# Delta attention on Trainium2: the end products of an iteration in columns of their own in the side bank, the query products moved up, and the scan steps spaced by half projections

## The chip, the cores and the metric

The kernel runs on the eight cores of one Trainium2 chip. Each core computes its share of the result from its own launch data, and no step waits for another core. The metric is the device time in microseconds of the slowest core. Every core has TensorE (PE in the rows; matmuls and weight loads), VectorE (DVE), ScalarE (ACT), GpSimd (POOL) and SyncE (SP), which here only issues transfers. Every engine works its own list in order and waits on semaphores; TensorE, ScalarE and VectorE reach the eight PSUM banks.

## The reference, cut to what matters

The kernel is a two-layer decoder with layer norms (linear attention, cross attention and a ternary feed-forward in layer 0; gated delta attention, retention and a gene feed-forward in layer 1). The change touches only the gated delta attention. With 16 heads of width 128, 4 sequences and 512 positions it is:

```python
mixed = silu(causal_conv4(x @ W_qkv)); q, k, v = split(mixed)
q = l2norm(q) * DK ** -0.5;  k = l2norm(k)
beta = sigmoid(x @ W_b);  g = -exp(A_log) * softplus(x @ W_a + dt_bias)
def step(S, inp):                      # over the 512 positions
    S = S * exp(g_t);  delta = (v_t - k_t @ S) * b_t
    S = S + outer(k_t, delta);  o_t = q_t @ S
o = rms_norm(o * silu(x @ W_z)) * norm_weight;  return o @ W_out
```

A core needs keys and values of all 512 positions, for the state, but only the last 64 positions of each sequence (OWN) as queries and outputs.

## The kernel before

`delta_attention` (L1119 on) solves the recurrence in chunks of 128 positions (C = 4). Its work is 32 "pairs": pair i is head i // 2 with two of the four sequences (the two streams s = 0, 1), so one head is an even and an odd pair. One loop over `it` runs 36 iterations. In iteration `it`, three pairs are in work at the same time: pair a = it is projected, pair n = it - 3 has its triangular inverse finished, and pair r = it - 4 goes through the scan over its four chunks. Each engine has one hand-written list of steps for an iteration, and that list alone sets its order.

**Projection of a** (TensorE L1400): K and V of both streams, 16 matmul steps (each of them two instructions in the trace), called in halves of two steps. ScalarE does the first tap of the convolution (`tap`, L1651) and a tanh (`tanh`, L1657), VectorE the three other taps (`conv_taps`, L1901) and the silu (`silu`, L1909). `turn_k` (L1410) and `turn_v` (L1425) transpose by TensorE, ScalarE copies the result out (`turned_k`, which also makes sums of squares; `turned_v` L1686). `gram` (L1417) forms K Kᵀ of each chunk; `scaled_gram` (L1919 to L1932) scales it into `n_t`.

**The inverse**: SyncE writes the 32x32 diagonal blocks of `n_t` to DRAM (`grams_of`, L1298), once for each pair. Behind the odd pair of a head it reads them back as rows of 64 blocks (`blocks_of`, L1307), GpSimd solves all of them in 31 steps (`solve`, L1833 and L1837), and SyncE writes the inverses out (`inverses_of`, L1315) and reads them into `u_both` (`inverse_of`, L1325). This happens once for each head, so once in two iterations. `turned_inverse` (VectorE L1944) then transposes them in the iteration where n is the head's even pair: pair a's blocks are made in odd iteration 2h + 1 and used in odd iteration 2h + 3. Two doublings follow: `off_left` (TensorE L1462), a copy by ScalarE, `off_both` (L1474, L1478), and on VectorE `double5`, `decayed_left` (L1964) and `double6` (L1970, L1972). `decays` (GpSimd L1815 makes `gm`, TensorE L1447 and L1449, ScalarE's `expo` L1693 makes `d_t`) supplies the decay factors of n in the whole of the side bank (`psum[7]`), one stream after the other.

**The scan of r**, for chunks c = 0 to 3: `weigh` (TensorE L1499), `weighted` (ScalarE L1706, L1709), `grow` (TensorE L1505), `carry` (VectorE L2009, L2011), `recall` (TensorE L1511), `remain` (VectorE L2003). Stream s has its own scan bank with a `first` and a `second` part of 128 columns.

**The end of an iteration**: `outputs` (TensorE L1519, L1521) writes the last two products of r into the same `first` and `second`, ScalarE scales one (`from_state`), VectorE adds them (`output`, L2017, the tile is part of `x_tok`). `queries` (TensorE L1488) writes the scores of n into columns 0 to 127 of the side bank, and VectorE's `end_invert` (L1979) makes `p_t` of them. In odd iterations `norms` (TensorE L1433) writes two columns of the same place, which is why it waits for `p_t`; `own_queries` or `own_gates` (L1528, L1538) use project bank 0. The first `weigh` of the next iteration waits for `output`, since it overwrites `second`.

Of the kernel before, what the change touches and what calls it, by code (L numbers as in the profile page):

```python
# [1118 lines left out]
def delta_attention(nc, A, x_tok, x_own, squares, columns, psum, later):  # L1119
# [14 lines left out]
    with ExitStack() as outer:  # L1134
# [9 lines left out]
        with ExitStack() as ctx:  # L1144
# [36 lines left out]
            p_t = [[sb(f"p_t{s}{d}", [P, OWN]) for d in range(2)] for s in range(S)]  # L1181
            rest, delta, state, rhs, o_state = (two(n, [P, P]) for n in ("rest", "delta", "state", "rhs", "o_state"))
# [7 lines left out]
            first, second = ([bank[:, n * P:(n + 1) * P] for bank in scan_bank] for n in range(2))  # L1190

# [4 lines left out]
            own_in, own_decay_in = sem("own_in"), sem("own_decay_in")  # L1196

            def staged(engine, stage, names):
# [4 lines left out]
            pe_side = staged("pe", "side", ["decay", "qk"])  # L1203
            pe_scan = staged("pe", "scan", ["w0", "grow0", "state_k1", "w1", "grow1", "state_k2", "w2", "grow2",
                                            "state_k3", "w3", "within", "state_q"])
            pe_query = Steps(sem("pe_query"), ["q", "z"])
            pe_norm_q, dve_norm_q = Steps(sem("pe_norm_q"), ["sums"]), Steps(sem("dve_norm_q"), ["sums"])
# [4 lines left out]
            act_side = staged("act", "side", ["decay"])  # L1212
            act_scan = staged("act", "scan", ["rest0", "rest1", "rest2", "delta", "o_state"])
            act_query = Steps(sem("act_query"), ["tap", "tanh", "square", "tanh_z"])
            act_output = Steps(sem("act_output"), ["square"])
# [3 lines left out]
            dve_invert = staged("dve", "invert", ["t5", "u5", "u_left", "u_right", "u_decay", "p_t"])  # L1219
            dve_scan = staged("dve", "scan", ["state0", "rhs1", "state1", "rhs2", "state2", "rhs3", "o"])  # L1220
            dve_query = Steps(sem("dve_query"), ["tap1", "tap2", "tap3", "silu", "z_gate"])
            pool_decay = staged("pool", "decay", ["gm"])
# [46 lines left out]
            def _(sp):  # L1269
# [60 lines left out]
                for b in range(B):  # L1330
                    sp.dma_start(own_decay[own_rows(b % S), b // S, :], decay[P - OWN:P, b * C + C - 1, :]) \
                        .then_inc(own_decay_in, 16)
# [19 lines left out]
            def _(pe):  # L1352
                for e in (pe_pre, *pe_project, *pe_turn, *pe_invert, *pe_side, *pe_scan, pe_query, pe_norm_q):
                    pe.sem_inc(*e.start())
# [73 lines left out]
                def norms(h):  # L1428

                    pe.wait_ge(*dve_invert[1].now(2 * h + 1 - SOLVED, "p_t"))  # L1430
                    pe.wait_ge(*act_query.now(h, "square"))
                    for t in range(OWN_TILES):
                        mm = pe.matmul(side_bank[:, t:t + 1], square_q[:, t * S:(t + 1) * S, :].rearrange("p b n -> p (b n)"),  # L1433
                                       squares[:, C_ONES, 0:1], start=True, stop=True)
                    mm.then_inc(*pe_norm_q.step("sums"))

                def decays(i, s):

                    pe.wait_ge(*pool_decay[s].now(i, "gm"))

                    if s:
                        pe.wait_ge(*act_side[0].now(i, "decay"))
                    else:
                        pe.wait_ge(*dve_invert[1].now(i - 1, "p_t"))

                        pe.wait_ge(*dve_norm_q.now(min((i + SOLVED) // 2, H) - 1, "sums"))
# [3 lines left out]
                        .then_inc(*pe_side[s].step("decay"))  # L1450
# [31 lines left out]
                def queries(i):  # L1482

                    pe.wait_ge(*act_side[1].now(i, "decay"))
                    pe.wait_ge(*dve_query.now(i // 2, "silu"))
                    for s in range(S):
                        h, b = at(i, s)
                        pe.matmul(side_bank[:, s * OWN:(s + 1) * OWN], keys(i, s, C - 1), q_own[h % HEADS][:, b, :],  # L1488
                                  start=True, stop=True).then_inc(*pe_side[s].step("qk"))

                def weigh(i, s, c):
# [22 lines left out]
                def outputs(i, s):  # L1514

                    h, b = at(i, s)
                    pe.wait_ge(*act_scan[s].now(i, "delta"))
# [25 lines left out]
                for it in range(PAIRS + SOLVED + 1):  # L1543
# [28 lines left out]
                    if has(a):  # L1572
                        turn_k(a, 0)
# [1204 lines left out]
```

## Time and profile before

| | us |
|---|---|
| median of 3 runs (lowest, highest) | 2424.02 (2415.43, 2427.38) |
| the profiled execution, whole | 2416.18 |
| its span (slowest core, core 3) | 2414.7 |
| span of the other cores | 2395.2 to 2408.0 |
| delta attention, from its first projection to its last output | 914 to 2240 |
| of the span, busy: PE, DVE, ACT, POOL | 1957.9, 1450.3, 1107.0, 869.7 |

The share of busy time is a mean over stages with different limits, so the stage itself has to be read: the waits of the stretch in which it runs evenly (1100 to 2100 us), then one pair of iterations in the timeline, engine by engine. A matmul's end is modelled, so distances between starts are safer than durations.

### The profile page before, as it was taken

Reading aid. Unit: us, or ns where it says so; the run is one execution under the profiler, and the core shown is the slowest. Engines: PE = TensorE matmul, PEld = TensorE weight load, DVE = VectorE, ACT = ScalarE, POOL = GpSimd, SP = SyncE. Lnnn points to the kernel's source line nnn. Section 1 sums busy time; section 2 is a strip of 40 time slices with the busy share of each in tenths; the row PEclk is TensorE's granted clock in tenths of the full one; section 3 lists DMA queues with packets and bytes.
Section 4 is the critical chain, followed back from the end, with each engine's and each line's share of the span. In section 5 each row is a group of like instructions: output and inputs, shape, how many; then the busy total and the mean of one; then the engine's idle time right before and its main releaser. Section 6 shows DMA issues by size and latency. Waiting matters only on the chain. (4 is left out here: it accounts for less than half of the span.)

```text
span 2414.7 us, 41633 instructions; the slowest of 8 cores (2395.2 to 2414.7 us)
## 1 busy us (share of the span) xinstructions
PE 1957.9 (81%) x11750; PEld 1165.6 (48%) x11750; DVE 1450.3 (60%) x2910; ACT 1107.0 (46%) x2644; POOL 869.7 (36%) x1240
## 2 busy tenths in 40 slices
PE   6999978876566657689898989898898989877784
PEld 2444434432233333355555656565555555555462
DVE  0555366775567755466676667676767667653225
ACT  1111147565566645455555545455555555542211
POOL 1110111110465540664456434654456445551000
PEclk9999989987778879989999999999999999995797
DMA  6000051110000000111101110111101110002800
GB/s 198 18 18 0 1 183 36 34 29 22 1 1 1 1 22 28 33 33 31 36 10 36 28 36 16 30 30 34 36 10 34 30 36 10 19 10 79 243 6 9
DMA packets 107598, 88.69 MB, mean 37 GB/s; under 512 B 76912, under 2 KB 86256, under 8 KB 104048
## 3 DMA queue, kind: packets, MB, share of 16 engines
q1 hardware_dynamic: 105648, 76.32, 11.5%
q10 hardware_dynamic: 1728, 9.71, 1.3%
q8 instruction: 103, 1.69, 0.3%
q14 instruction: 119, 0.97, 0.1%
HBM read 76.55 MB, written 8.91 MB: 35 GB/s over the span
## 5 line engine op out<-in xcount | busy, mean ns | idle before, releaser
L1400 PE MATMUL bank<-da_x_t,da_weights 128*128 128x512 f32 x1024 | 530.4, 645 | 8.3 <-DVE da_conv_q L1985 5.0
L1833 POOL TENSOR_TENSOR da_outer_product<-da_blocks_in,da_blocks_inv 64x31 f32<-64x31 f32 (+15 forms) x496 | 260.9, 526 | 262.3 <-DMA da_blocks_in<-da_grams 192.4
L1837 POOL TENSOR_TENSOR da_blocks_inv<-da_blocks_inv,da_outer_product 64x31 f32<-64x31 f32 (+15 forms) x496 | 273.6, 552 | 72.0 <-POOL da_outer_product L1833 1.3
L1400 PEld LDWEIGHTS bank<-da_x_t,da_weights 128*128 128x128 f32 x1024 | 187.5, 203 | 160.0 <-issue 158.0
L1815 POOL TENSOR_TENSOR da_gm<-squares,da_g_log 128x512 f32<-128x512 f32 x64 | 66.2, 1044 | 311.1 <-PE bank L1449 311.1
L1901 DVE SCALAR_TENSOR_TENSOR da_v_feat<-bank,da_taps,da_v_feat 128x511 f32<-128x511 f32 (+2 forms) x192 | 143.7, 749 | 51.6 <-ACT da_v_feat L1651 38.0
L1901 DVE SCALAR_TENSOR_TENSOR da_k_feat<-bank,da_taps,da_k_feat 128x511 f32<-128x511 f32 (+2 forms) x192 | 143.5, 747 | 27.5 <-ACT da_k_feat L1651 13.6
L852 PE MATMUL bank<-w_tern,tf_xq_t 128*128 128x352 bf16 x512 | 105.8, 368 | 38.6 <-DVE tf_h L1038 38.6
L529 ACT ACTIVATE xa_probs<-bank,xa_neg_max 128x512 f32<-128x512 f32 x128 | 87.0, 684 | 78.2 <-DVE xa_neg_max L613 75.5
L613 DVE TENSOR_REDUCE xa_neg_max<-bank 128x1 f32<-128x512 f32 x128 | 82.3, 685 | 63.8 <-PE bank L450 63.8
L1686 ACT ACTIVATE da_v_tok<-bank,da_root 128x128 f32<-128x128 f32 x256 | 73.2, 371 | 94.6 <-PE bank L1425 94.6
L429 POOL TENSOR_TENSOR x_tok<-x_tok,xa_mixed 128x512 f32<-128x512 f32 x16 | 20.3, 1268 | 229.4 <-DVE xa_mixed L634 229.4
L460 PE MATMUL bank<-squares,xa_probs 128*128 128x128 f32 x512 | 74.3, 289 | 34.9 <-DVE xa_probs_t L625 30.7
L460 PEld LDWEIGHTS bank<-squares,xa_probs 128*128 128x128 f32 x512 | 57.9, 147 | 91.3 <-issue 91.3
L1706 ACT ACTIVATE da_rest<-bank,da_scales 128x128 f32<-128x128 f32 x192 | 62.3, 362 | 78.1 <-PE bank L1499 76.3
L813 POOL TENSOR_SCALAR tf_h<-tf_h 128x1408 f32<-128x1408 f32 x16 | 79.0, 4936 | 51.7 <-ACT tf_h L945 51.1
L280 POOL TENSOR_TENSOR la_q_t<-la_q_relu,la_decay_row 128x512 f32<-128x512 f32 x16 | 20.7, 1302 | 208.2 <-ACT la_q_relu L239 93.3
L852 PEld LDWEIGHTS bank<-w_tern,tf_xq_t 128*128 128x128 bf16 x512 | 54.2, 111 | 86.0 <-issue 52.9
L2003 DVE SCALAR_TENSOR_TENSOR da_rhs<-bank,da_neg_decay,da_v_tok 128x128 f32<-128x128 f32 x192 | 59.4, 346 | 59.5 <-PE bank L1511 57.7
L450 PE MATMUL bank<-xa_ctx_tok,xa_x_scaled 64*128 64x512 f32 x256 | 82.9, 732 | 13.8 <-DMA xa_ctx_tok<-ctx_dram 11.0
L1505 PEld LDWEIGHTS bank<-da_rest,da_k_tok 128*128 128x128 f32 x384 | 61.4, 213 | 64.2 <-issue 63.7
L1505 PE MATMUL bank<-da_rest,da_k_tok 128*128 128x128 f32 x384 | 71.8, 314 | 22.2 <-ACT da_rest L1706 22.2
(342 smaller groups left out, 4345.8 us busy)
## 6 DMA issues: line engine op xcount, KB each, us to landing
da_weights<-qkvz_dram SPq DMA_DIRECT2D x16, 1024.0 KB, 5.1
raw<-gate_t_dram ACTq DMA_DIRECT2D x4, 1408.0 KB, 14.4
la_x_t<-x_t_dram SPq DMA_DIRECT2D x4, 1024.0 KB, 11.1
x_tok<-x_dram SPq DMA_DIRECT2D x1, 4096.0 KB, 29.2
xa_ctx_tok<-ctx_dram SPq DMA_DIRECT2D x16, 256.0 KB, 3.0
xa_ctx_t<-ctx_tiles_dram SPq DMA_DIRECT2D x16, 256.0 KB, 2.8
da_grams<-x_tok SPq DMA_DIRECT2D x128, 32.0 KB, 1.7
da_blocks_in<-da_grams SPq DMA_DIRECT2D x16, 256.0 KB, 3.6
```

What stands on the lines that cost most here:

```text
L450: mm = pe.matmul(score_bank(j, g)[:, :], x_scaled[t % 2][rows, j * P:(j + 1) * P], ctx_tok[t % 2][rows, :], start=True, stop=True)
L460: mm = pe.transpose(turn_bank[g][:, j * P:(j + 1) * P], probs[t % 2][:, g, j, n * P:(n + 1) * P], ident)
L529: act.activation(probs[t % 2][:, g, j, :], score_bank(j, g)[:, :], ACT.Exp, bias=neg_max[t % 2][:, j, g:g + 1], accum_out=total[t % 2][:, ...
L613: dve.tensor_reduce(neg_max[t % 2][:, j, g:g + 1], score_bank(j, g)[:, :], AX.X, ALU.max, negate=True) \
L813: pool.tensor_scalar(h[i % 2][s][:, :], h[i % 2][s][:, :], ROUND - 128.0, ROUND + 127.0, ALU.max, ALU.min) \
L852: mm = pe.matmul(psum[k % 2 * 2 + up][:, 0:CHUNK], xq_t[s][:, c, :], gate_w(c, up, k), start=c == 0, stop=c == KT - 1)
L1400: mm = pe.matmul(project_bank[s][:, :], weights[h % 2][:, c, K + n, :], x_t[:, c, b, :], start=c == 0, stop=c == KT - 1)
L1505: pe.matmul(first[s], k_tok[i % TOKENS][:, s, c, :], rest[s][:, :], start=True, stop=True) \
L1686: did = act.activation(v_tok[i % VALUES][:, s, c, :], turn_bank[:, c * P:(c + 1) * P], ACT.Copy, scale=root[i % 2][:, s, c:c + 1])
L1833: pool.tensor_tensor(product, blocks_in[:, 0:j, j:j + 1].to_broadcast(shape), blocks_inv[:, j:j + 1, j:Z0].to_broadcast(shape), ALU.mult) \
L1837: pool.tensor_tensor(blocks_inv[:, 0:j, j:Z0], blocks_inv[:, 0:j, j:Z0], product, ALU.subtract) \
L1901: dve.scalar_tensor_tensor(conv[:, k:SEQ], project_bank[s][:, 0:SEQ - k], taps[:, h, (K + n) * TAPS + 3 - k:(K + n) * TAPS + 4 - k], conv[ ...
```

## The change

**Banks.** The side bank's first 384 columns get names: `within` and `recalled` (the two last products of r, both streams in one tile, each stream on its own 64 rows) and `scores` (of n); `norm_sums` takes two columns behind them. `outputs`, `from_state` and `output` become one step each for both streams instead of one for each stream; `p_t` is one tile for both. The scan banks now hold only the scan.

**Waits.** The first `weigh` waits for `delta` of the pair before instead of for `output`. `norms` no longer waits for `p_t`. `outputs` waits for `expo` of the second stream of n, for `p_t` and for the output before. `decays` of stream 0 waits for `expo` of the last pair, `output`, `p_t` and the norms. `from_state` waits for the scores of n.

**TensorE's order.** A scan step now stands behind a half projection nearly everywhere. `turn_v` of the last pair's stream 1 moves behind the second `weigh`; `decays(n, 0)` moves up ahead of the second `grow`; `off_left(5)` moves ahead of the third `weigh` and `off_both(5)` ahead of the second `turn_k`; `own_queries`/`own_gates` go ahead of the last half projection (`products(1, 1, 2, 3)`) and of `off_both(6)`; `turn_v(a, 0)` goes from before the own products to the end.

**VectorE's order.** `conv_taps` of V, stream 0, moves behind `double5` and `remain(3)`; `decayed_left` moves ahead of `scaled_gram(a, 1)`; `turned_inverse` moves ahead of `remain(2)`; the query's taps go ahead of `double6`, its silu ahead of the last silu; `output` goes behind that silu. **ScalarE's order** follows; the sums of squares become a step of their own (`key_sums`).

```diff
@@ delta_attention
+            within, recalled, scores = (side_bank[:, n * P:(n + 1) * P] for n in range(3))
+            norm_sums = side_bank[:, 3 * P:3 * P + OWN_TILES]
+            query_bank = project_bank[0]
@@ norms
-                    pe.wait_ge(*dve_invert[1].now(2 * h + 1 - SOLVED, "p_t"))
                     pe.wait_ge(*act_query.now(h, "square"))
@@ decays
-                        pe.wait_ge(*dve_invert[1].now(i - 1, "p_t"))
-                        pe.wait_ge(*dve_norm_q.now(min((i + SOLVED) // 2, H) - 1, "sums"))
+                        pe.wait_ge(*act_side.now(i - 1, "decay1"))
+                        pe.wait_ge(*dve_output.now(i - 2, "o"))
+                        pe.wait_ge(*dve_scores.now(i - 1, "p_t"))
+                        pe.wait_ge(*dve_query.now(min((i + SOLVED) // 2, H) - 1, "norms"))
@@ weigh
-                        pe.wait_ge(*dve_scan[s].now(i - 1, "o"))
+                        pe.wait_ge(*act_scan[s].now(i - 1, "delta"))
@@ outputs
+                def outputs(i):
+                    pe.wait_ge(*act_side.now(min(i + 1, PAIRS - 1), "decay1"))
+                    pe.wait_ge(*dve_scores.now(i, "p_t"))
+                    pe.wait_ge(*dve_output.now(i - 1, "o"))
+                    for s in range(S):
+                        h, b = at(i, s)
+                        pe.wait_ge(*act_scan[s].now(i, "delta"))
+                        pe.matmul(within[own_rows(s), :], p_t[i % 2][:, s, :], delta[s][:, :], start=True, stop=True)
+                        mm = pe.matmul(recalled[own_rows(s), :], q_own[h % HEADS][:, b, :], state[s][:, :], start=True, stop=True)
+                    mm.then_inc(*pe_out.step("out"))
@@ tensor, order of an iteration
+                    products(0, 0, 0, 1)
                     scan(r, weigh, 0)
-                    products(0, 0, 0, 1)
-                    if has(a - 1):
-                        turn_v(a - 1, 1)
+                    products(0, 0, 2, 3)
                     scan(r, grow, 0)
-                    products(0, 0, 2, 3)
...
+                    products(1, 0, 0, 1)
                     scan(r, recall, 1)
-                    products(1, 0, 0, 1)
+                    products(1, 0, 2, 3)
                     scan(r, weigh, 1)
-                    products(1, 0, 2, 3)
+                    if has(a - 1):
+                        turn_v(a - 1, 1)
+                    if has(n):
+                        decays(n, 0)
                     scan(r, grow, 1)
...
+                    scan(n, off_left, 5)
                     scan(r, weigh, 2)
-                    scan(n, off_left, 5)
                     products(0, 1, 2, 3)
                     scan(r, grow, 2)
+                    scan(n, off_both, 5)
...
-                    scan(r, weigh, 3)
-                    products(1, 1, 2, 3)
-                    scan(n, off_both, 6)
                     if has(a):
-                        turn_v(a, 0)
                         if a % 2 == 0:
                             own_queries(a // 2)
                         else:
                             own_gates(a // 2)
-                    scan(r, outputs)
+                    scan(n, off_both, 6)
+                    products(1, 1, 2, 3)
+                    if has(r):
+                        outputs(r)
+                    if has(a) and a % 2 == 1:
+                        norms(a // 2)
                     if has(n):
                         queries(n)
-                    if has(a) and a % 2 == 1:
-                        norms(a // 2)
+                    if has(a):
+                        turn_v(a, 0)
@@ vector, order of an iteration
                     scan(r, carry, 1)
-                    if has(a):
-                        conv_taps(a, 1, 0, "k")
-                    scan(r, remain, 2)
                     if has(n):
                         turned_inverse(n)
+                    scan(r, remain, 2)
                     if has(a):
                         silu(a, 1, 0, "k")
                         scaled_gram(a, 0)
                     scan(r, carry, 2)
-                    if has(a):
-                        conv_taps(a, 0, 1, "v")
                     scan(n, double5)
                     scan(r, remain, 3)
                     if has(a):
+                        conv_taps(a, 0, 1, "v")
+                    scan(n, decayed_left)
+                    if has(a):
                         scaled_gram(a, 1)
                         silu(a, 0, 1, "v")
-                    scan(n, decayed_left)
...
```

## Rows read from the trace of the kernel before

**Rows 1.** The page: its first line, and the granted clock in 40 slices.

```profile
span 2414.7 us, 41633 instructions; the slowest of 8 cores (2395.2 to 2414.7 us)
...
PEclk9999989987778879989999999999999999995797
```

**Rows 2.** Waits of 1100 to 2100: who for whom, total us, times, longest.

```profile
POOL da_gm L1815 <- PE bank L1449: 266.3, 26, 15.9
...
PE bank L1433 <- DVE da_p_t L1979: 48.5, 13, 3.8
...
PE bank L1499 <- DVE x_tok L2017: 32.9, 12, 3.0
...
PE bank L1505 <- ACT da_rest L1706: 18.2, 37, 1.2
```

**Rows 3.** Timeline of PE, 1500 to 1582: start, us, form, count [idle before, releaser].

```profile
1514.05 0.88 PE L1433 MATMUL bank<-squares,da_square_q 128*128 128x1 f32 x4 [3.73 <-DVE da_p_t L1979]
...
1515.79 3.62 PE L1400 MATMUL bank<-da_x_t,da_weights 128*128 128x512 f32 x4
...
1520.91 1.93 PE L1400 MATMUL bank<-da_x_t,da_weights 128*128 128x512 f32 x4
...
1553.12 0.80 PE L1499 MATMUL bank<-da_v_tok,da_u 128*128 128x128 f32 x4 [2.63 <-DVE x_tok L2017]
...
1558.57 1.20 PE L1505 MATMUL bank<-da_rest,da_k_tok 128*128 128x128 f32 x4 [1.23 <-ACT da_rest L1706]
1559.55 3.07 PE L1400 MATMUL bank<-da_x_t,da_weights 128*128 128x512 f32 x4
...
1572.39 0.61 PE L1499 MATMUL bank<-da_rhs,da_u 128*128 128x128 f32 x4
```

**Rows 4.** Windows: busy us (instructions) of each engine, granted clock, DMA share, GB/s.

```profile
1500.00:1700.00 200.00, 178.52 (x1312) 117.66 (x1311) 135.87 (x297) 107.23 (x298) 105.38 (x187) 0.93 0.12 30
...
1515.00:1516.00 1.00, 1.00 (x5) 1.00 (x6) 0.16 (x1) 0.34 (x1) 0.76 (x2) 0.50 0.00 0
```

**Rows 5.** Timeline of SyncE's transfers: start of the issues, their us, count.

```profile
1014.90 0.47 SPq L1315 DMA_DIRECT2D da_inverses<-da_blocks_inv  x1
...
1084.73 0.47 SPq L1315 DMA_DIRECT2D da_inverses<-da_blocks_inv  x1
...
1583.47 1.78 SPq L1298 DMA_DIRECT2D da_grams<-x_tok  x4
...
1632.51 0.45 SPq L1315 DMA_DIRECT2D da_inverses<-da_blocks_inv  x1
...
2179.72 0.45 SPq L1315 DMA_DIRECT2D da_inverses<-da_blocks_inv  x1
```

**Rows 6.** Timeline of DVE in the first iteration that uses an inverse.

```profile
1021.53 1.33 DVE L1944 STREAM_TRANSPOSE da_t<-da_u 32x256 f32<-32x256 f32 x3 [10.07 <-DMA da_u<-da_inverses]
```

**Rows 7.** Timeline of DVE in an even-running odd iteration.

```profile
1570.65 0.60 DVE L2003 SCALAR_TENSOR_TENSOR da_rhs<-bank,da_neg_decay,da_v_tok 128x128 f32<-128x128 f32 x2
1571.17 1.32 DVE L1944 STREAM_TRANSPOSE da_t<-da_u 32x256 f32<-32x256 f32 x3
...
1583.85 0.75 DVE L1964 TENSOR_TENSOR da_u<-da_u,da_d_t 128x256 f32<-128x256 f32 x2
```

**Rows 8.** Timeline of PE behind the wait of rows 6.

```profile
1023.11 1.32 PE L1462 MATMUL bank<-da_t,x_tok 32*32 32x32 f32 x32 [3.35 <-DVE da_t L1944]
1024.36 3.78 PE L1400 MATMUL bank<-da_x_t,da_weights 128*128 128x512 f32 x4
```

**Rows 9.** Timeline of POOL and DVE just behind the end of a solve.

```profile
1553.04 2.04 POOL L1815 TENSOR_TENSOR da_gm<-squares,da_g_log 128x512 f32<-128x512 f32 x2
...
1553.34 3.12 DVE L1909 SCALAR_TENSOR_TENSOR da_v_feat<-da_half_tanh,da_v_feat 128x512 f32<-128x512 f32 x1
```

**Rows 10.** Timeline of DVE and ACT: the last value half's taps, a copy of turned values.

```profile
1506.63 2.46 DVE L1901 SCALAR_TENSOR_TENSOR da_v_feat<-bank,da_taps,da_v_feat 128x511 f32<-128x511 f32 x3 [1.74 <-ACT da_v_feat L1651]
...
1507.56 1.14 ACT L1686 ACTIVATE da_v_tok<-bank,da_root 128x128 f32<-128x128 f32 x4 [1.03 <-PE bank L1425]
```

More of the change, by code:

```diff
@@ L1180, in delta_attention @@
             outer_product = sb("outer_product", [BLOCKS, Z0 * Z0 // 4])
-            p_t = [[sb(f"p_t{s}{d}", [P, OWN]) for d in range(2)] for s in range(S)]
-            rest, delta, state, rhs, o_state = (two(n, [P, P]) for n in ("rest", "delta", "state", "rhs", "o_state"))
+            p_t = [sb(f"p_t{d}", [P, S, OWN]) for d in range(2)]
+            rest, delta, state, rhs = (two(n, [P, P]) for n in ("rest", "delta", "state", "rhs"))
+            o_state = sb("o_state", [P, P])
             conv_q, square_q = sb("conv_q", [P, B, OWN]), sb("square_q", [P, B, OWN])
@@ L1218, in delta_attention @@
             dve_turned = Steps(sem("dve_turned"), ["t"])
[L1219 to L1222, printed above, removed]
+            dve_invert = staged("dve", "invert", ["t5", "u5", "u_left", "u_right", "u_decay"])
+            dve_scores = Steps(sem("dve_scores"), ["p_t"])
+            dve_output = Steps(sem("dve_output"), ["o"])
+            dve_scan = staged("dve", "scan", ["state0", "rhs1", "state1", "rhs2", "state2", "rhs3"])
+            dve_query = Steps(sem("dve_query"), ["tap1", "tap2", "tap3", "silu", "z_gate", "norms"])
+            pool_decay = Steps(sem("pool_decay"), each("gm", S))
             pool_pre = Steps(sem("pool_pre"), ["zero0", "zero1", "zero_t"])
@@ L1512, in recall @@
                         .then_inc(*pe_scan[s].step(f"state_k{c}"))
-                def outputs(i, s):
-                    h, b = at(i, s)
-                    pe.wait_ge(*act_scan[s].now(i, "delta"))
-                    pe.wait_ge(*dve_invert[s].now(i, "p_t"))
-                    pe.matmul(first[s][own_rows(s), :], p_t[s][i % 2][:, :], delta[s][:, :], start=True, stop=True) \
-                        .then_inc(*pe_scan[s].step("within"))
-                    pe.matmul(second[s][own_rows(s), :], q_own[h % HEADS][:, b, :], state[s][:, :], start=True, stop=True) \
-                        .then_inc(*pe_scan[s].step("state_q"))
+                def outputs(i):
[8 more added lines that the diff above has]
+                    mm.then_inc(*pe_out.step("out"))
                 def own_queries(h):
@@ L1589, in _ @@
                     products(1, 1, 0, 1)
-                    scan(r, recall, 3)
+                    scan(r, weigh, 3)
                     if has(a):
@@ L1973, in double6, with end_invert @@
                         .then_inc(*dve_invert[s].step("u_decay"))
-                def end_invert(i, s):
-                    dve.wait_ge(*pe_side[1].now(i, "qk"))
-                    dve.wait_ge(*pe_scan[s].now(i - 2, "within"))
-                    dve.tensor_tensor(p_t[s][i % 2][:, :], side_bank[:, s * OWN:(s + 1) * OWN], d_t[s][:, C - 1, P - OWN:P], ALU.mult) \
-                        .then_inc(*dve_invert[s].step("p_t"))
+                def end_invert(i):
+                    dve.wait_ge(*pe_scores.now(i, "qk"))
+                    dve.wait_ge(*pe_out.now(i - 2, "out"))
+                    dve.wait_ge(*act_output.now(i - 1, "o_state"))
+                    dve.wait_ge(*act_side.now(i, "decay1"))
+                    for s in range(S):
+                        did = dve.tensor_tensor(p_t[i % 2][:, s, :], scores[:, own_rows(s)], d_t[s][:, C - 1, P - OWN:P], ALU.mult)
+                    did.then_inc(*dve_scores.step("p_t"))
                 def taps_q(h):
```

173 lines of the change are left out of this document (89 added, 84 removed).

## The prediction, as it was made before the changed kernel ran

> **What bounds the kernel now.** I read the page first: the span is 2414.7 us and TensorE's granted clock is high through the right half of its slices, but not at its top [rows 1]. Only the delta stage is touched, so I then read the waits of 1100 to 2100 us, where it runs evenly. TensorE waits there for `p_t` in front of `norms` (48.5 us), for `output` in front of the first `weigh` (32.9) and for `rest` (18.2): 99.6 of 1000 us [rows 2]. The timeline shows where: at the end of every iteration, 3.73 us in odd ones, 2.63 and then 1.23 in even ones [rows 3]. SyncE's timeline gives the rhythm. The inverses of a head go out once in two iterations, first and last at 1084.73 and 2179.72 with 14 distances between, so **78.2 us for two iterations** [rows 5]. The waits take 99.6 / 1000 x 78.2 = 7.8 us of them.
>
> They cost more than themselves. Behind the 3.73 us the next half projection takes 3.62 us, a later one 1.93 [rows 3], and in that stretch the granted clock is 0.50, the lower level of 1.2 GHz [rows 4]; behind the even end one takes 3.07 [rows 3]. The clock of 200 us of the stage is 0.93 [rows 4]. With half pulses at 0.50 that is 14% of the time at the lower level, of which half is lost: 0.07 x 78.2 = 5.5 us. So TensorE's own work at the full clock is 78.2 - 7.8 - 5.5 = **65 us for two iterations**. If nothing else bound the stage, the change could take 13 us off each.
>
> **Part by part.** *Output in own columns.* The first `weigh` waits for `delta`, ready before `outputs` is issued, no longer for the chain `outputs`, `from_state`, `output`. *Norms in own columns.* The wait for `p_t` goes; the squares were made one iteration earlier. The new waits of `outputs` (the factors of n's second stream, the older `p_t` and output) are for work that both orders finish well before it. `decays(n, 0)` now waits for `output`, `p_t` and the norms of the last iteration, with two projections ahead of it; behind it in TensorE's queue stand `grow(1)` and everything else. `from_state` waits for the scores, one step later than its operands: half a microsecond of ScalarE, with only the output behind it. I cost these at nothing beyond this; the cover is the 7 us of projections at the head of the iteration. *Own products and queries ahead of V1's second half.* Their taps now run beside that half, so project bank 0 is free when the next iteration starts; but the half, and with it the last `tap` and `conv_taps`, comes later. *Half projections between scan steps.* They cover the hops to ScalarE and VectorE, the 18.2 us of `rest`. All instructions stay, apart from two 64-row copies and two adds that become one each.
>
> So the idle ends of TensorE should go. **What is late next?** I follow the longest loop: the diagonal blocks of head h go through SyncE, GpSimd's solve and SyncE back, and are wanted two iterations later. Three pieces:
> - from the issue of the blocks, 1583.47, to that of the inverses, 1632.51: 49.0 us [rows 5];
> - from there to the start of `turned_inverse`: 1021.53 - 1014.90 = 6.6 us, in the first iteration that uses one, where VectorE stood 10.07 us for it [rows 5, 6];
> - from `turned_inverse`, 1571.17, to the issue of the blocks, 1583.47: 12.3 us [rows 5, 7].
>
> Together 67.9 us, hidden today under 78.2. Where it did bind, at the first head, the distance was 1084.73 - 1014.90 = 69.8 us [rows 5].
>
> The change makes the third piece longer. Two VectorE steps come between `turned_inverse` and the blocks: `remain(2)`, 0.60, and `decayed_left`, 0.75 [rows 7]; together with `weigh(2)`, 0.61 [rows 3], which now stands behind `off_left(5)` and partly beside them, I take 1.6. The loop is then **69.5 us**, above TensorE's 65 and a microsecond or two of hand-overs. Two iterations can't be shorter, whatever TensorE's order gains: 2 or 3 us of idle time come back, in odd iterations, in front of `off_left(5)` and of `decays(n, 0)`. The latter waits for `gm`, which GpSimd makes only behind the solve (2.04 us for two [rows 9]), and the change moves it up. POOL's 266.3 us of waiting for it [rows 2] shrink accordingly.
>
> How long a gap TensorE may have before its clock falls decides the rest. In the first iteration that waited, a gap of 3.35 us left the next steps at the lower level: 3.78 us for a half projection, 1.32 for the step before [rows 8]. At 1.93 for a full-clock half, that step costs 1.8 us more; with `weigh(2)` and `grow(2)`, which then double, it is about 3 us inside the third piece: 72.5, and 73.5 with a microsecond of waits behind it. The new gaps are shorter but there are two of them, so I take the clock to fall in part of the iterations: estimate for two iterations, between 69.5 and 73.5, **71.5 us**.
>
> The page "TensorE: Matmul & The Clock Gate" of the Trainium skill (section "HAM oscillation — how this bites in real kernels") describes a loop in which a wait in each turn throws the clock back each turn. By it, the loop of the blocks would come with slow steps in every odd iteration, and the sum would be the second case below rather than the first.
>
> **Sum.** 14 distances x (78.2 - 71.5) = 93.8 us gained. Against it: the first distance, 69.8, is bound by the loop already and gets 2 longer. In the last three iterations nothing is projected: the order without projections puts `weigh(2)` between `off_left(5)` and `grow(2)`, about one microsecond each, 3. So 89 us off the profiled execution's own 2416.2: 2327. That execution lies 8 us below the median of the three runs (2424.0); I put the forecast half of it higher, at **2331 us**.
>
> **Bounds of what the trace of before does not show.** The gaps' effect: nothing (69.5) to a fall in each odd iteration (73.5); 14 times that is 28 us down and up. Collisions of VectorE and GpSimd: the silu beside `gm` took 3.12 us [rows 9]; in the new order that place of GpSimd falls on other VectorE work, so between 2.4 us less and 2.4 more for two iterations, off the loop in most places; I take nothing.
>
> The page "SBUF — State Buffer" of the Trainium skill (section "Who interferes with whom") says that a VectorE instruction with two SBUF inputs and a GpSimd one that reads SBUF shut each other out, the second to issue waiting. The 3.12 us agree; by it the denser VectorE would lengthen the solve as well, an estimate of less than 1 us for each silu that comes to lie on it.
>
> **The rivals.**
> - *The clock falls in each odd iteration* (73.5): 2416.2 - 14 x 4.7 + 5 + 4 = 2359. For it speak rows 8; against it, that the gap may stay under 3 us.
> - *The hand-over at the end of an iteration becomes the wait* (76). The last value half is later; behind it come its tap, three conv taps (2.46), a tanh, the copy of turned values (1.14) [rows 10] and then ScalarE's `rest` that `grow(0)` wants. Counted from the last half's end, that is 6 us, and the first `grow` stands 5 to 6 us behind it: covered, but only just. With 3 to 4 us in each two iterations, and some clock, it is 2416.2 - 14 x 2.2 + 5 + 4 = 2394.
> - *The loop of the blocks does not bind*, since a denser stage makes the blocks earlier than I think; TensorE's 65 and 2 of hand-overs set the end: 2416.2 - 14 x 11.2 + 5 + 4 = 2268. Against it: pieces one and two are measured and hold no step that the change shortens.
> - *The change does not do what it says*: TensorE waits as long as before, now for `u_decay` or the own products: 2416 to 2424, no change.
> - *Slower*: `off_both(6)` now stands ahead of the last half projection, and waits for a ScalarE copy queued behind `roots` and the later tanh of V. If that copy comes over 6.5 us after TensorE arrives, in each iteration, two iterations pass 78.2 + 1 and it is slower; with 7.5 each (65 + 15) it is 2416.2 + 14 x 1.8 + 5 + 4 = 2450. Against it: with the steps set out in the new order by the durations of the rows, the copy is ready within half a microsecond of TensorE's arrival.
>
> **How the numbers follow.** Forecast 0.49, clock in each odd iteration 0.20, hand-over 0.15, loop not binding 0.06, no change 0.04, slower 0.06. A measurement of this kernel tells about 0.5% (12 us) from no change: faster 0.90, same 0.04, slower 0.06. The range goes from 69.5 in every distance (2416.2 - 14 x 8.7 + 5 = 2299, so 2300) to just under the hand-over case, 2390; the forecast's and the clock's cases lie in it, and some two thirds of the hand-over's.
>
> **What would show it.** Right: the distances of SyncE's inverses near 71.5; VectorE's `turned_inverse` waiting for the transfer in odd iterations; POOL's wait for `decays` (266.3) nearly gone; L1433 without a wait on `p_t`, the first `weigh` without one on `output`; TensorE idle in odd iterations before `off_left(5)`, and none at the ends. Wrong: `turned_inverse` never waiting for a transfer (the loop does not bind); waits on `rest` or on the copy in front of `off_both(6)` in every iteration; distances over 76.

## The result, and the profile after

The changed kernel's median is 2334.14 us (four runs, 2314.92 to 2396.14) against 2425.70 for the kernel before, run again beside it. The ratio is **0.961, with a 95% interval of 0.9503 to 0.9716**, and the comparison leaves out runs in which some cores showed a lower clock. The forecast was 2331. The profiled execution took 2314.92 us.

The page of after, its first line and the granted clock in 40 slices; they answer to [rows 1]:

```profile
span 2313.4 us, 41553 instructions; the slowest of 8 cores (2295.0 to 2313.4 us)
...
PEclk9999989988687887989999999999999999977887
```

The spans differ by 101.3 us. SyncE's timeline says where, read as in [rows 5]:

```profile
1012.21 0.48 SPq L1323 DMA_DIRECT2D da_inverses<-da_blocks_inv  x1
...
1083.11 0.47 SPq L1323 DMA_DIRECT2D da_inverses<-da_blocks_inv  x1
...
1512.44 0.45 SPq L1323 DMA_DIRECT2D da_inverses<-da_blocks_inv  x1
...
1533.37 1.78 SPq L1306 DMA_DIRECT2D da_grams<-x_tok  x4
...
1583.78 0.45 SPq L1323 DMA_DIRECT2D da_inverses<-da_blocks_inv  x1
...
2084.12 0.45 SPq L1323 DMA_DIRECT2D da_inverses<-da_blocks_inv  x1
```

The 14 distances from 1083.11 to 2084.12 average **71.50 us**, before 78.21. That is 94.0 us. The first inverses go out 2.7 us earlier, the first distance is 1.1 longer (70.9), the stretch from the last inverses to TensorE's last `outputs` is 5.8 shorter (53.1 against 58.9), and what follows takes the same 176 us.

These are the slowest cores, core 3 before and core 2 after. As a mean over the eight cores the distance is 77.66 before and 71.21 after. The last stretch, here up to VectorE's last `output`, is 54.3 before (49.8 to 60.5) and 55.5 after (53.7 to 59.6), so the 5.8 is a difference between two cores and not a gain of the change.

A distance is the sum of three pieces, each averaged over the stage: inverses' issue to `turned_inverse` 6.83, `turned_inverse` to the blocks' issue 14.06, blocks' issue to inverses' issue 50.61. Before they were 16.3 (of which nearly 10 was no wait for the transfer, since `turned_inverse` simply came late in VectorE's list), 12.37 and 49.54.

Waits of 1100 to 2000 us (900 long, [rows 2] cover 1000): who for whom, total us, times, longest.

```profile
POOL da_gm L1834 <- PE bank L1457: 147.3, 15, 13.8
...
PE bank L1455 <- POOL da_gm L1834: 37.6, 12, 4.0
...
DVE da_t L1962 <- DMA da_u<-da_inverses: 35.7, 12, 3.9
...
PE bank L1513 <- ACT da_rest L1719: 15.3, 12, 1.5
...
PE bank L1470 <- DVE da_t L1962: 9.8, 8, 2.5
```

The waits of `norms` for `p_t` and of the first `weigh` for `output` are gone. In their place VectorE's `turned_inverse` waits for the transfer once in each two iterations, and TensorE's `decays` (L1455) once for GpSimd's `gm`. The wait for `rest` has not shrunk per iteration.

PE's timeline at the odd iteration of 1500 to 1525, beside [rows 3]:

```profile
1504.33 0.72 PE L1513 MATMUL bank<-da_rest,da_k_tok 128*128 128x128 f32 x4 [0.98 <-ACT da_rest L1719]
...
1513.83 2.05 PE L1455 MATMUL bank<-da_gm,squares 128*128 128x512 f32 x2 [4.01 <-POOL da_gm L1834]
...
1515.74 1.20 PE L1513 MATMUL bank<-da_rest,da_k_tok 128*128 128x128 f32 x4
...
1517.59 2.43 PE L1408 MATMUL bank<-da_x_t,da_weights 128*128 128x512 f32 x4
...
1521.58 0.87 PE L1470 MATMUL bank<-da_t,x_tok 32*32 32x32 f32 x32 [0.23 <-DVE da_t L1962]
```

Windows of the same stretch and of the stage (columns as in [rows 4]; the number before the last two is the granted clock):

```profile
1513.90:1515.90 2.00, 2.00 (x4) 0.78 (x5) 0.00 (x0) 0.00 (x0) 1.19 (x3) 0.50 0.41 86
...
1520.00:1522.00 2.00, 1.77 (x33) 1.61 (x32) 1.94 (x6) 0.23 (x2) 0.00 (x0) 1.00 0.00 0
1100.00:2000.00 900.00, 832.57 (x6470) 554.72 (x6469) 640.86 (x1436) 503.58 (x1455) 506.90 (x882) 0.98 0.13 30
```

After 4.01 us without work, one of the longest of the twelve gaps, the clock stands at its lower level, 0.50 (1.2 GHz): `decays` takes 2.05 us where the even iteration's takes 1.02. By `off_left(5)` it is back at 1.00, and `off_left(5)` takes 0.87 to 0.89 us behind all twelve gaps. So the slow steps lie ahead of it, in time that the loop leaves over.

### The profile page after: what moved, and what is told of

The parts are those of the page before. It is cut to its first block and busy times, and to the rows that moved or that the text cites. A ratio compares the mean times of both kernels' runs of the same rounds, so it can differ in the third digit from the quotient of the medians.

```text
span 2313.4 us, 41553 instructions; the slowest of 8 cores (2295.0 to 2313.4 us)
## 1 busy us (share of the span) xinstructions
PE 1890.8 (82%) x11750; PEld 1134.1 (49%) x11750; DVE 1401.7 (61%) x2878; ACT 1072.0 (46%) x2612; POOL 882.0 (38%) x1240
## 5 line engine op out<-in xcount | busy, mean ns | idle before, releaser
L1408 PE MATMUL bank<-da_x_t,da_weights 128*128 128x512 f32 x1024 | 502.2, 616 | 2.0 <-ACT da_decay_end L1654 1.4
L1852 POOL TENSOR_TENSOR da_outer_product<-da_blocks_in,da_blocks_inv 64x31 f32<-64x31 f32 (+15 forms) x496 | 273.1, 551 | 274.6 <-DMA da_blocks_in<-da_grams 204.6
L1408 PEld LDWEIGHTS bank<-da_x_t,da_weights 128*128 128x128 f32 x1024 | 181.4, 196 | 148.6 <-issue 146.2
L1455 PE MATMUL bank<-da_gm,squares 128*128 128x512 f32 x128 | 74.9, 670 | 76.9 <-POOL da_gm L1834 76.8
L2032 DVE SCALAR_TENSOR_TENSOR da_state<-da_state,da_decay_end,bank 128x128 f32<-128x128 f32 x128 | 40.2, 344 | 104.6 <-PE bank L1513 103.3
L1675 ACT ACTIVATE da_k_tok<-bank 128x512 f32<-128x512 f32 x64 | 38.2, 597 | 137.8 <-PE bank L1418 137.8
L852 PEld LDWEIGHTS bank<-w_tern,tf_xq_t 128*128 128x128 bf16 x512 | 53.1, 110 | 85.3 <-issue 53.7
## 6 DMA issues: line engine op xcount, KB each, us to landing
raw<-gate_t_dram ACTq DMA_DIRECT2D x4, 1408.0 KB, 15.1
```

Source lines behind the costliest of these rows:

```text
L852: mm = pe.matmul(psum[k % 2 * 2 + up][:, 0:CHUNK], xq_t[s][:, c, :], gate_w(c, up, k), start=c == 0, stop=c == KT - 1)
L1408: mm = pe.matmul(project_bank[s][:, :], weights[h % 2][:, c, K + n, :], x_t[:, c, b, :], start=c == 0, stop=c == KT - 1)
L1455: pe.matmul(side_bank[:, :], squares[:, C_AFTER, :], gm[s][:, :, :].rearrange("p c n -> p (c n)"), start=True, stop=False)
L1852: pool.tensor_tensor(product, blocks_in[:, 0:j, j:j + 1].to_broadcast(shape), blocks_inv[:, j:j + 1, j:Z0].to_broadcast(shape), ALU.mult) \
```

## The experiments

The theory: the loop of the diagonal blocks (SyncE, GpSimd's solve, SyncE, VectorE, SyncE) now sets the 71.5, and TensorE has room under it. The rivals: TensorE's own order and its clock set the time, or a wait nobody took down. Every run stands beside runs of the kernel before on the same chip, which all ratios refer to. "Distance" is the mean of the 14.

### Shorter solves

In `e1_after_short_solve` and `e2_before_short_solve`:

```diff
@@ solve
+    SOLVE = [j for j in range(2 ** FIRST_LEVEL - 1, 0, -1) if j not in range(12, 20)]
...
-                    for j in range(Z0 - 1, 0, -1):
+                    for last, j in zip([None] + SOLVE, SOLVE):
```

> The changed kernel with 8 of the 31 steps of the solve left out (j = 12 to 19, the widest ones, so the inverses of the 32x32 blocks are incomplete): about 12 us less of GpSimd in each solve. If the loop blocks, solve, inverses, turned_inverse, blocks binds (71.5 us for two iterations), the distance of the inverses' issues falls until TensorE binds, at 66 to 68 us: 14 distances give 50 to 75 us less than the changed kernel, about 2255 us. If TensorE or the hand-overs at an iteration's end bind, it stays at 71 to 72 us and the time at 2315 to 2335.

Measured: 2236.41 us, ratio 0.9313 (0.9273 to 0.9353); distance **67.42**. Its waits of PE, 1100 to 2000:

```profile
PE bank L1514 <- ACT da_rest L1720: 33.9, 16, 3.8
```

The loop binds in the changed kernel: four microseconds come off each two iterations without a step of TensorE touched. What remains is TensorE, at a clock of 0.98, with a few waits for `rest`.

> The kernel before with the same 8 steps of the solve left out. The loop was 67.9 us under a distance of 78.2, so it should stay at 77.5 to 78.5 us; only the first distance (69.8, bound by the loop) and the stretch before the last inverses get 10 us each: 2395 to 2410 us. If the solve bound the kernel before too, the distance would fall by several us and the time by over 50.

Measured: 2346.03 in the profiled run, a single comparable run; distance **75.07**. A miss. Before the change the loop was not binding, and yet a shorter solve brings 3 us for two iterations. Something else depends on *when* the solve ends.

### Longer solves

Steps j = 13 to 18 make their product twice, in `e3_after_long_solve` and `e4_before_long_solve`:

```diff
@@ solve
+                        if j in range(13, 19):
+                            pool.tensor_tensor(product, blocks_in[:, 0:j, j:j + 1].to_broadcast(shape),
+                                               blocks_inv[:, j:j + 1, j:Z0].to_broadcast(shape), ALU.mult) \
+                                .then_inc(*pool_solve.step(f"again{j}"))
+                            pool.wait_ge(*pool_solve.now(h, f"again{j}"))
```

> The changed kernel with six steps of the solve (j = 13 to 18) computing their product twice: about 4.8 us more GpSimd time in each solve, the result the same. If the loop binds, every distance grows by all of it, to about 76.3 us, and the time by 16 x 4.8 = 77 us to about 2395. If TensorE binds, under 10 us more.

Measured: 2389.36 in the profiled run, a single comparable run; distance 75.98, that is +4.5 for a solve of 55.5 instead of 50.6. The added idle time stands in front of `decays`:

```profile
PE bank L1455 <- POOL da_gm L1834: 90.5, 11, 9.5
```

> The kernel before with the same longer solve. The loop would be 72.7 under 78.2: the distances stay, the ends of the stage take 2 to 3 times 4.8 us, so 2425 to 2440 us. If the solve bound it, 77 us more.

Measured: ratio **0.9924** (0.9897 to 0.9951), distance **75.63**. A second miss, and a telling one: the kernel before is *faster* with more work in GpSimd. A shorter and a longer solve both help it, so its solve ended at a bad moment.

[Rows 9] show the moment: `gm`, issued right behind the solve, beside the silu of V, 3.12 us. Here are all silus of V of 1100 to 2000, count and min, median and max in ns. First the kernel before:

```profile
L1909 DVE SCALAR_TENSOR_TENSOR da_v_feat<-da_half_tanh,da_v_feat x46: 681/754/3128, 1111.4 to 1984.1; 128x512 f32<-128x512 f32 x46
```

The changed kernel:

```profile
L1927 DVE SCALAR_TENSOR_TENSOR da_v_feat<-da_half_tanh,da_v_feat x51: 680/693/1184, 1103.2 to 1997.4; 128x512 f32<-128x512 f32 x51
```

The kernel before with the longer solve:

```profile
L1914 DVE SCALAR_TENSOR_TENSOR da_v_feat<-da_half_tanh,da_v_feat x48: 679/692/1176, 1115.8 to 1998.5; 128x512 f32<-128x512 f32 x48
```

In the timeline of before eight of these silus last 2.95 to 3.13 us, in 900 us or 11.5 times two iterations; in the two others none is over 1.2. In all eight GpSimd starts `gm` just ahead of the silu and goes straight on to the gating of two outputs. For the silu of [rows 9]:

```profile
1555.05 0.86 POOL L1846 TENSOR_TENSOR x_tok<-x_tok,da_z_gate 128x128 f32<-128x128 f32 x2
```

The burst of four operations ends at 1555.91, and the silu 0.55 us later. A new theory follows: this collision was part of the 78.2, and the change escaped it by moving the two apart in time. The kernel before supports it by itself. Over its eight cores, the 68 distances that begin with a silu of over 2 us average 78.6 us, the 36 others 76.1.

### The collision by itself

`e9_gm_behind_silu` is the kernel before with one wait more, on GpSimd:

```diff
@@ decays, GpSimd
+                    if i % 2 == 0 and has(i + 2):
+                        pool.wait_ge(*dve_project[1].now(i + 2, "silu_v"))
```

> The kernel before with one wait added on GpSimd: gm of a head's first pair waits for the last silu of V of the pair two later, which is the silu that took 3.12 us beside gm and the two outputs on GpSimd. Nothing is shortened. If that collision was part of the 78.2 us, as e2 and e4 suggest (75.1 and 75.6 with a shorter and a longer solve alike), two iterations take 75 to 76 us, no silu takes over 1.3 us and the time falls by 30 to 40 us. If something else in e2 and e4 did it, 78 us as before.

Measured: 2378.94 us, ratio **0.9886** (0.9864 to 0.9909); distance 76.07. DVE and POOL in its timeline, which stand in [rows 9] for before:

```profile
1535.01 0.69 DVE L1911 SCALAR_TENSOR_TENSOR da_v_feat<-da_half_tanh,da_v_feat 128x512 f32<-128x512 f32 x1
...
1536.14 2.23 POOL L1817 TENSOR_TENSOR da_gm<-squares,da_g_log 128x512 f32<-128x512 f32 x2
```

And its wait for `rest`, 1100 to 2100, where [rows 2] have 18.2:

```profile
PE bank L1505 <- ACT da_rest L1706: 9.3, 29, 0.8
```

A wait *added* makes the kernel 1.1% faster. The collision cost 78.2 - 76.1 = 2.1 us for two iterations, 14 x 2.1 = 30 us in all; by the means over the eight cores, 77.66 and 75.85, it is 1.8 and 25. In part it is the shorter wait for `rest`, 0.7 us for two iterations. The granted clock of the stage, 0.95 against 0.93, gives an estimate of 0.02 x 78 = 1.6 more. The distances of e2 and e4 are 1.0 and 0.4 us below that of e9; what takes these off stays open.

### The columns alone

`e5_banks_only` has the columns, the steps merged over both streams and the waits, and every engine's order as it was before, but for `norms` ahead of `queries`:

```diff
@@ tensor, order of an iteration: after (-) to e5 (+)
-                    products(0, 0, 0, 1)
                     scan(r, weigh, 0)
-                    products(0, 0, 2, 3)
+                    products(0, 0, 0, 1)
+                    if has(a - 1):
+                        turn_v(a - 1, 1)
                     scan(r, grow, 0)
...
@@ vector
-                    scan(n, decayed_left)
                     if has(a):
                         scaled_gram(a, 1)
                         silu(a, 0, 1, "v")
+                    scan(n, decayed_left)
```

> One part alone: the end products in columns of their own and the waits that go with it, with all engines in the order of the kernel before (only norms stands ahead of queries, as in the changed kernel). The waits of TensorE on p_t (48.5 us) and on output (32.9 us) should go, and with them the slow clock behind them: two iterations 78.2 - 3.7 - 2.6 - 5 = 67 us by TensorE alone, but the loop's third piece is that of before (12.3 us), so not under 68 to 69. I expect 70 to 74 us for two iterations, since rest still comes late behind the first weigh: 2325 to 2370 us. The rival, that the orders bring the gain, expects 77 us and over 2400.

Measured: 2292.26 us, ratio **0.9527** (0.9509 to 0.9546), the fastest kernel here that does the whole solve; distance 69.41. Its PE waits and its window, 1100 to 2000:

```profile
PE bank L1408 <- DVE da_conv_q L2003: 12.0, 13, 1.2
...
PE bank L1513 <- ACT da_rest L1718: 9.9, 34, 0.6
```

```profile
1100.00:2000.00 900.00, 859.70 (x6614) 565.53 (x6612) 664.48 (x1477) 530.90 (x1501) 516.46 (x910) 0.99 0.13 31
```

The pieces are 6.97 + 12.47 + 49.97: the loop, with the third piece as short as before. TensorE no longer waits for `gm`, and no silu of V is over 1.2 us, so e5 has escaped the collision as well. The columns with their waits are enough for more than the whole gain, and the new orders on top of them take about 2 us for two iterations back. What the new orders would bring with the old placement was not run.

### Single pieces of the change

`e6_old_wait`, after with the wait of the first `weigh` put back:

```diff
@@ weigh
+                        pe.wait_ge(*dve_output.now(i - 1, "o"))
```

> The changed kernel with one wait put back: the first weigh waits for output of the pair before again (beside delta). In the new order output stands at VectorE's end of the iteration, behind the last silu, so TensorE should stand 3 to 4 us in front of the first weigh in each iteration, with the slow clock behind it: two iterations 77 to 82 us, 2400 to 2470 us. If the columns are of no use in the new order, nothing changes.

Measured: 2322.57, ratio 0.965 (0.962 to 0.9679), distance 70.90. A miss for my range, and the theory of the loop explains it:

```profile
PE bank L1508 <- DVE x_tok L2038: 52.5, 25, 3.1
```

TensorE waits 52.5 us in 900 for `output` again, and the wait for `gm` is gone: the idle time has moved, inside the slack that the loop leaves. So in the new order the changed wait of the first `weigh` is worth nothing in the even stretch. At the end of the stage it is: from the last inverses to the last `output` e6 takes 61.1 us as a mean over the cores, the changed kernel 55.5.

`e7_gram_before_decayed`, VectorE only:

```diff
@@ vector
-                    scan(n, decayed_left)
                     if has(a):
                         scaled_gram(a, 1)
+                    scan(n, decayed_left)
```

> The changed kernel with scaled_gram(a, 1) ahead of decayed_left on VectorE, as in the kernel before: the blocks leave 0.75 us (odd) to 1.4 us earlier. If the loop binds, two iterations take 0.7 us less: 70.8, 10 us in all (2315 to 2325 against 2334), hard to tell by time but plain in the distances. If it doesn't bind, 71.5 as before.

Measured: 2305.0, ratio 0.9589 (0.9559 to 0.962); distance 70.77, third piece 13.24 instead of 14.06. One 0.75 us step out of the third piece takes 0.7 off the mean distance (0.8 by the means over the cores).

`e8_decays_late`, TensorE only:

```diff
@@ tensor, order of an iteration
-                    if has(n):
-                        decays(n, 0)
                     scan(r, grow, 1)
...
                     if has(a):
                         gram(a, 0)
+                    if has(n):
+                        decays(n, 0)
```

> The changed kernel with decays(n, 0) back behind gram(a, 0) on TensorE, so that TensorE no longer waits 3.1 us for gm and has 4 us more work behind the first weigh. If that wait is only what the loop leaves over, the idle time moves to the wait for the transposed inverse and two iterations stay at 71 to 72 us. If the wait for gm is itself the cost of the new order, they fall by 2 to 3 us, and the time by 30 to 40.

Measured: 2335.16 (2329.12 the fastest), ratio 0.9691 (0.9666 to 0.9716); distance 72.26.

```profile
PE bank L1470 <- DVE da_t L1962: 31.9, 10, 4.5
```

And one such wait in PE's timeline, beside [rows 8]:

```profile
1310.44 1.32 PE L1470 MATMUL bank<-da_t,x_tok 32*32 32x32 f32 x32 [3.44 <-DVE da_t L1962]
...
1312.70 3.62 PE L1408 MATMUL bank<-da_x_t,da_weights 128*128 128x512 f32 x4
```

Without the wait for `gm` the idle time stands in front of `off_left(5)`, so the 37.6 us of after are no cost of their own. But here the gap lies inside the loop, the slow clock behind it does too, and the third piece is 15.1: this is the mechanism of the prediction's 73.5, at 72.3.

### Trying to shorten the loop further

`e10_early_gram` moves the gram of stream 1 and its scaling forward in after; `e11_banks_and_early_gram` does so in e5:

```diff
@@ e10, tensor
-                    products(1, 1, 0, 1)
-                    scan(r, weigh, 3)
                     if has(a):
                         gram(a, 1)
+                    products(1, 1, 0, 1)
+                    scan(r, weigh, 3)
@@ e11, tensor: e5 (-) to e11 (+)
-                    products(1, 1, 0, 1)
                     scan(r, recall, 3)
                     if has(a):
                         gram(a, 1)
+                    products(1, 1, 0, 1)
+                    products(1, 1, 2, 3)
                     scan(n, off_left, 6)
                     scan(r, weigh, 3)
-                    products(1, 1, 2, 3)
```

> The changed kernel with gram(a, 1) ahead of the last but one half projection on TensorE and scaled_gram(a, 1) ahead of the taps of V, stream 0, and of decayed_left on VectorE: the blocks leave some 3 us earlier behind turned_inverse. If the loop binds, two iterations take 68 to 69 us, near TensorE's limit (67.4 with the short solve), 30 to 45 us less than the changed kernel in all. If the new order loses its time elsewhere, 71 to 72 us.

Measured: fastest runs 2324.26 and 2330.06, ratio 0.9665 (0.963 to 0.9699), distance 71.49. A miss: no gain. The pieces are 8.58 + 12.98 + 49.93; the first is over its 6.8, so the loop no longer binds in most turns. TensorE now waits for the taps of V:

```profile
PE bank L1548 <- DVE da_v_feat L1919: 26.9, 13, 2.3
PE bank L1538 <- DVE da_v_feat L1919: 16.3, 12, 1.7
```

The scaling ahead of V's taps holds up the own products. One silu of the stretch takes 2.9 us again. A run that puts back only the place of the scaling was not made.

> The columns alone (e5) in nearly the old orders, with recall(3) and gram(a, 1) ahead of both last half projections on TensorE, and scaled_gram(a, 1) ahead of double5 and remain(3) on VectorE: the third piece falls from 12.5 to about 10 us. By the loop 66.6 us, by TensorE about 67: I expect 67 to 68 us for two iterations, against 69.4 in e5, 20 to 30 us less in all (2265 to 2275 on the same chip as e5). If e5 was bound by TensorE and hand-overs alone, 69 to 70 us.

Measured: 2297.9, ratio 0.9542 (0.9523 to 0.9561), distance 70.11. A miss too. The third piece fell to 11.5, but the first grew to 8.80, and TensorE has short waits of its own:

```profile
PE bank L1507 <- DVE da_u L1987: 16.5, 35, 0.6
PE bank L1408 <- DVE da_conv_q L2003: 12.0, 13, 1.3
```

Behind one such gap of 0.90 us a half projection takes 3.23 us instead of 1.9. With the loop out of the way the distance is still 70.1, so in this order TensorE and its hand-overs hold it there. e11 also moved TensorE's steps, so how low e5 would come with a shorter loop alone is not shown.

`e12_change_again` is the changed kernel itself, on the same chip as e10 and e11; e5 ran on another.

> The changed kernel itself, beside e10 and e11 on the same chip: 71.5 us for two iterations, ratio to the kernel before 0.955 to 0.97. e5 was at 0.953 with 69.4, so the changed kernel should come out slower than e5, by about 14 x 2.1 = 29 us or 1.2% of the kernel before: 0.965.

Measured: fastest runs 2313.29 and 2316.23, ratio 0.9613 (0.9585 to 0.9641), distance 71.33. Each ratio being to the kernel before on its own chip, the columns alone (0.9527, 0.9509 to 0.9546) are 0.9% faster, and the intervals do not meet. e11 (0.9542), on this chip, agrees.

## Why the prediction was right, and where its steps missed

**The loop becomes the bound: right.** Taking nearly 14 us of solve away (blocks' issue to inverses' issue, 50.6 to 36.8) frees 4, and then TensorE binds (e1), adding 4.9 costs 4.5 (e3), and 0.75 us out of the third piece gives 0.7 (e7). `turned_inverse` waits for its transfer 12 times in 900 us, once in each odd iteration, as forecast.

**TensorE's own work, 65 us: about right.** With the short solve the distance is 67.4, of which 33.9 / 900 x 67.4 = 2.5 are waits for `rest`.

**Two iterations at 71.5: the sum came out, its terms did not, and that is luck.** I had 49.0 + 6.6 + 13.9 = 69.5 for the loop and 2 for the slow clock. The runs show 50.6 + 6.8 + 14.1 and nothing for the clock: the clock does fall behind the wait for `gm` (4.01 us idle, `decays` 2.05), but is at 1.00 by `off_left(5)`. The loop was taken 2 us too short and the clock 2 us too dear, and the two cancel. The 49.0 was one instance; the mean of before was 49.5. The other 1.1 us is mostly a slower solve: its 31 products average 551 ns after the change and 526 before in the page's costliest groups, 0.8 us for a solve (e5, with the orders of before, has 49.97 for the piece). The traces of all cores say where the 0.8 lies. Take the shortest operation of each shape as its length, and add up what a solve's operations take beyond it. Those that overlap a VectorE instruction with two operands in SBUF take 1.57 us more before, 2.37 after (e5 1.92); all others 0.50 and 0.48. So by this count it is contention with VectorE, the lengthening of the solve that the prediction named and left out of its sum. No run varied it alone. The slow clock inside the loop was priced rightly, for the wrong kernel: e8 has it.

**"I take nothing" for the collisions: wrong.** This step failed, though the total does not show it. On the loop they cost the 0.8 us just named. Off the loop the error is larger. I had the row, 3.12 us, and put what it would meet "off the loop in most places". I asked only whether the change would make new collisions on the loop, not what the old one cost in a kernel bound by TensorE's hand-overs. It cost about 2 us of 78.2 (e9); e2 and e4 lose it by accident, at 75.1 and 75.6. Behind the silu stand V's turn, the copy and `rest`, and with e9 the waits for `rest`, 18.2 per 1000 us before, are 9.3. The miss did not spoil the total, because I read the new distance from the loop and not by subtracting savings from 78.2. But it means that the 7.8 us of waits and 5.5 of slow clock included a collision that belongs to no step of the change.

The Trainium skill's page "SBUF — State Buffer" (section "Who interferes with whom") says that a VectorE instruction with two SBUF inputs contends with a GpSimd one that reads SBUF, and that the order of issue decides which of the two is held up. The trace agrees: `gm` was issued 0.30 us ahead, and the silu is held up over all four operations of GpSimd's burst, both `gm` and both output gatings, 3.12 us for a step that otherwise takes 0.69.

**"They cover the hops to ScalarE and VectorE, the 18.2 us of `rest`": wrong.** After the change `rest` still costs 15.3 us in 900, 1.2 for two iterations, before 1.4. It is 9.9 in e5, with the orders of before. As a whole the new orders lose on top of the columns: distance 71.4 (71.50 and 71.33) against 69.4. About 1.6 of that is the third piece (14.06 against 12.47), which the prediction had priced at 1.6 and charged to "the change", without asking whether the columns could be had without it. Of the orders' parts only `decayed_left` was undone alone (e7, 0.7); the rest of the 1.6 was not separated, and the 0.6 us of solve is mostly the contention above (2.37 against 1.92).

**The ends of the stage: taken too long, but most of the 12 us says little.** I took the first distance 2 longer and the last iterations 3 slower. On the slowest cores they are 1.1 longer and 5.8 shorter, and the first inverses go out 2.7 earlier; (2 - 1.1) + (3 + 5.8) + 2.7 = 12.4 is the 12 us by which the profiled execution undercuts the sum's 2327. But core 3 before had the longest end of its eight, 60.5 us. In e12, the same kernel as after, the slowest core has 59.4. By the means over the cores the first distance is 0.5 longer, the end 1.2 longer, the first inverses come 6.0 earlier, and what follows is 2.5 shorter. So both terms had the right sign and were too large. Why the first inverses come earlier was not tried.

**The wait of POOL for `decays`, "nearly gone": no.** 147.3 in 900, before 266.3 in 1000. The later `gm` of a head still wait until TensorE has used the earlier ones, for 11.33 us at 1528 in POOL's timeline.

**The rivals.** *Clock in each odd iteration* is half there: the clock falls, in a place that costs nothing. The page "TensorE: Matmul & The Clock Gate" of the Trainium skill (section "HAM oscillation — how this bites in real kernels") describes just this, a wait in each turn that throws the clock back each turn; the trace agrees on the fall in part of the turns (behind the twelve gaps `decays` takes 1.10 to 2.05 us), but the loop absorbs it. *Hand-over* (76): no, `rest` waits 1.2 us for two iterations. *Loop not binding*: no in after; in e10 and e11 it is so. *Slower*, by a wait of `off_both(6)` for ScalarE's copy: 0.2 us once among TensorE's waits of after in 1000 us; e10 has one, 9.8 us in 900, 0.8 the longest.

## What to carry to other kernels

Before reordering the busiest engine, walk the longest loop through the slow helpers and add it up as means over the stage, not from one instance; every step put into that loop costs nearly its full length as soon as the loop binds. Measure the parts of a change alone: here the data placement in the old orders was faster than the whole change, and the reordering on top of it gave some back. Compare a stretch that happens once, such as the end of a stage, over all cores before it is called a gain. Where one instruction lasts several times its median, find its partner in time: ordering the two by a wait can be worth more than the wait costs.

## What the runs showed of the hardware that I had not expected

- VectorE's silu of 128x512, two operands in SBUF, takes 0.69 us alone and up to 3.13 beside a burst of GpSimd, two `gm` and two output gatings, 2.87 us in all; it does not get in between any two of the four. More work on GpSimd (e4) or a wait on it (e9) then makes the kernel 0.8 and 1.1% faster.
- It goes both ways: the solve's small operations on GpSimd, each under 1.3 us, take 2.37 us more for a solve where they overlap such VectorE instructions, 1.57 in the kernel before.
- A gap of 0.90 us in front of a half projection is followed by 3.23 to 3.28 us for it instead of 1.9 (e5, e11), at some even ends and not at others. In e5's timeline of PE:

```profile
1566.85 3.28 PE L1408 MATMUL bank<-da_x_t,da_weights 128*128 128x512 f32 x4 [0.90 <-DVE da_conv_q L2003]
```

What stood ahead of the gap was not varied, and a kernel without this wait for the query's taps was not tried.
